# Batch norm of the edges: most records aggregated seven groups before the end

## Chip, cores and metric

The kernel runs on one core of a Trainium2 chip. The time is the device time of one execution in microseconds; a kernel's time is the median of its runs.

## What is computed

A layer of a graph network with 6250 nodes, 200000 edges sorted by target, and 128 channels, all in float32:

```python
h = relu(layernorm(x))
e = concat([h[src], edge_attr], 1) @ w1.T + b1          # 200000 x 128
e = elu(batchnorm(e, bn1_w, bn1_b))                     # over all edges
agg = segment_sum(e, dst, n) / maximum(count, 1)
y = concat([h, agg], 1) @ w2.T + b2
out = x + elu(batchnorm(y, bn2_w, bn2_b))
```

The batch norm over the edges needs the mean and the variance of all 200000 rows before any of them can go on.

## The kernel before

**Node stage.** VectorE, GpSimd and ScalarE make the layer norm of the nodes; TensorE multiplies it with the first half of w1; the product plus b1 is the table `p_table` in HBM. The indices are turned, and VectorE decides with `flag` whether the targets of each group of 512 edges span fewer than 48 nodes. Each engine's program holds both branches of what follows the gather stage, one for narrow and one for wide groups.

**Gather stage** (`turn_b` on each engine). An edge's value is the row of its source in `p_table` plus the edge's attributes times the second half of w1. A group is 512 edges (128 x 4); there are 390 whole groups and a tail of 80 x 4 edges, 391 in all. They run as one turn of 12, 31 turns in a hardware loop, and a last turn of 6 with the tail behind it: groups 0 to 383 are in the looped turns and the first one, groups 384 to 390 come after them. For each group

- SyncE loads attributes (three groups a load), and stores finished values to `z_edges`, three groups a store;
- GpSimd issues four indirect gathers (`gather`, L508) into one of twelve slots; a slot needs the product of twelve groups before;
- TensorE turns the next group's attributes (L648), counts edges per target with the hot matrix (`window_counts`, L669), and makes the product (`product`): weights times attributes (L657), then transposes of the gathered rows added on top (L660). It works in this order, so the counts of a group stand ahead of its product;
- ScalarE copies attributes (L831) and values (`keep_z`, L839) out of PSUM;
- VectorE makes the hot matrix of the group (`count_hot`, L989), adds the counts of the group before to the table (`add_counts`, L1006), and takes the statistics of the group before (`statistics`, L985): a record of six numbers (count, mean and sum of squares, twice) a group and channel in `stats`.

**Between the stages.** VectorE aggregates all 391 records into mean and variance (L1036). GpSimd adds eps and raises to -1/2 (L537, L539). VectorE makes the constants in `bn_constants` (L1026 to L1032): scale, mean times scale, bias minus that, and that plus one, each waiting for the step before. A signal (`bn1_ready`, L1038) releases GpSimd, which then loads the flag (L568), branches, and starts. SyncE in the meantime stores the tail's values (L394), loads its flag, and starts loading stored values (`load_z`, L409): the first two chunks of three groups need only the attribute slots to be free; the next two need every store to have landed and every statistic to be taken. Behind these four stands the copy of the counts through HBM (`invert_counts`, L415 and L417).

**Edge stage** (`turn_c`). GpSimd applies scale and bias to two groups at a time (`line_now`, L550); its first call needs chunk 0, its second chunks 0 and 1. TensorE turns the result (L699), ScalarE takes the exponent (L860), VectorE makes the elu (L1047), TensorE sums by target (L710), and the windows are added to the table. In the first turn, behind the third elu, VectorE inverts the counts (L1067 to L1071); SyncE's queue has the store and the reload of the inverse ahead of most loads of the second turn.

**Node stage.** Mean, second product, second batch norm (`bn_constants` again, behind L1182) and output.

What sets the order is the program text of each engine and the semaphores. The value of a whole group's record goes to:

```python
dve.bn_stats(stats[:, ds(n, 1), :].rearrange("p n f -> p (n f)"), z_buf[:, s % EB, 0:K * rows])
```

## Time and profile before

| | |
|---|---|
| median of 3 runs | 2611.65 us (2610.52 to 2614.74) |
| the profiled execution | 2615.37 us |
| its span in the trace | 2612.3 us |
| GpSimd busy | 1820.0 us (70% of the span) |
| TensorE busy (matmul) | 1809.7 us (69%) |
| VectorE busy | 962.4 us (37%) |
| granted TensorE clock, mean | 0.853 |

The rows come from the one profiled execution; all times count from the start of its span. Engines are named PE (TensorE matmul), PEld (its weight load), DVE (VectorE), ACT (ScalarE), POOL (GpSimd) and SPq (SyncE's queue). L550 is line 550 of the kernel. Busy shares are means over stages that have different limits; the chain of waits tells for each moment who was waited for.

### The profile page before, as it was taken

Reading aid. Unit: us, or ns where it says so; the run is one execution under the profiler, and the core shown is the slowest. Engines: PE = TensorE matmul, PEld = TensorE weight load, DVE = VectorE, ACT = ScalarE, POOL = GpSimd, SP = SyncE. Lnnn points to the kernel's source line nnn. Section 1 sums busy time; section 2 is a strip of 40 time slices with the busy share of each in tenths; the row PEclk is TensorE's granted clock in tenths of the full one; section 3 lists DMA queues with packets and bytes.
Section 4 is the critical chain, followed back from the end, with each engine's and each line's share of the span. In section 5 each row is a group of like instructions: output and inputs, shape, how many; then the busy total and the mean of one; then the engine's idle time right before and its main releaser. Section 6 shows DMA issues by size and latency. Waiting matters only on the chain.

```text
span 2612.3 us, 43469 instructions
## 1 busy us (share of the span) xinstructions
PE 1809.7 (69%) x12227; PEld 1333.4 (51%) x12227; DVE 962.4 (37%) x2151; ACT 767.7 (29%) x1282; POOL 1820.0 (70%) x1950
## 2 busy tenths in 40 slices
PE   5666666666666666666666666666666588888886
PEld 4444444444444444444444444444444477777773
DVE  5422222222222222222222222222222688888886
ACT  5222222222222222222222222222222355555554
POOL 4777777777777777777777777777777355555553
PEclk9888888788878878788878788878888799999997
DMA  5544444444444444444444444444444566666651
GB/s 159 164 161 152 156 160 151 158 154 154 160 149 160 159 150 161 149 159 161 148 160 156 152 161 149 160 154 154 160 149 139 192 211 211 212 212 215 208 175 50
DMA packets 163477, 424.84 MB, mean 163 GB/s; under 512 B 33512, under 2 KB 53502, under 8 KB 163451
## 3 DMA queue, kind: packets, MB, share of 16 engines
q1 hardware_dynamic: 112972, 321.73, 34.6%
q0 software_dynamic: 50048, 102.50, 14.7%
q10 hardware_dynamic: 432, 0.33, 0.0%
q8 instruction: 9, 0.15, 0.0%
q14 instruction: 16, 0.13, 0.0%
HBM read 315.57 MB, written 108.86 MB: 162 GB/s over the span
## 4 chain that ended last, share of the span: by engine, by line
POOL 54%; issue 23%; PE 10%; DVE 4%; ACT 4%; DVEq 2%; DMA 1%; POOLq 1%; SPq 1%; ACTq 0%
POOL edge_buf L508 51%; PE ps L699 5%; ACT edge_buf L860 3%; PE ps L710 3%; POOL edge_buf L550 2%; DVE edge_buf L1047 2%; DVEq L1058 2%; PE ps L720 1%; POOL idx_now L504 1%; DMA p_table<-edge_buf 1%; POOLq L52 0%; PE ps L772 0%; PE ps L773 0%; DVE bn_mv L1036 0%; PE ps L660 0%
## 5 line engine op out<-in xcount | busy, mean ns | idle before, releaser
L508 POOL DMA_INDIRECT edge_buf<-p_table,idx_now x1564 | 1490.9, 953 | 458.3 <-issue 443.1
L660 PEld LDWEIGHTS ps<-ident,edge_buf 128*128 128x128 f32 x3128 | 496.8, 237 | 1015.9 <-DMA edge_buf<-p_table,idx_now 979.5
L660 PE MATMUL ps<-ident,edge_buf 128*128 128x128 f32 x3128 | 556.6, 333 | 661.0 <-DMA edge_buf<-p_table,idx_now 660.7
L985 DVE BATCH_NORM_STATS2 stats<-edge_buf 128x512 f32 (+1 forms) x391 | 271.3, 694 | 1434.4 <-ACT edge_buf L839 1429.2
L839 ACT ACTIVATE edge_buf<-ps 128x512 f32<-128x512 f32 x391 | 233.3, 597 | 1498.4 <-PE ps L660 1498.4
L657 PE MATMUL ps<-edge_buf,wT 128*128 128x512 f32 (+1 forms) x782 | 542.7, 782 | 0.0
L550 POOL TENSOR_SCALAR edge_buf<-edge_buf,bn_k 128x1024 f32<-128x1024 f32 x196 | 262.3, 1339 | 238.1 <-PE ps L699 223.3
L648 PE MATMUL ps<-ident,edge_buf 128*128 128x128 f32 x1564 | 299.7, 326 | 0.6 <-DVE flag L973 0.6
L860 ACT ACTIVATE edge_buf<-ps,minus_one 128x1024 f32<-128x1024 f32 x196 | 217.9, 1112 | 222.7 <-PE ps L699 222.7
L1047 DVE SCALAR_TENSOR_TENSOR edge_buf<-edge_buf,ps 128x1024 f32<-128x1024 f32 x196 | 238.1, 1215 | 67.6 <-ACT edge_buf L860 67.6
L831 ACT ACTIVATE edge_buf<-ps 128x512 f32<-128x512 f32 x391 | 232.1, 594 | 29.2 <-PE ps L648 23.2
L710 PE MATMUL ps<-edge_buf,one_hot 128*64 128x128 f32 x3128 | 215.3, 280 | 33.6 <-DVE edge_buf L1047 33.3
L648 PEld LDWEIGHTS ps<-ident,edge_buf 128*128 128x128 f32 x1564 | 237.2, 172 | 0.8 <-issue 0.8
L699 PE MATMUL ps<-ident,edge_buf 128*128 128x128 f32 x1564 | 208.5, 277 | 27.2 <-POOL edge_buf L550 27.0
L710 PEld LDWEIGHTS ps<-edge_buf,one_hot 128*64 128x64 f32 x3128 | 167.8, 137 | 73.0 <-DVE edge_buf L1047 67.3
L699 PEld LDWEIGHTS ps<-ident,edge_buf 128*128 128x128 f32 x1564 | 174.6, 142 | 35.8 <-POOL edge_buf L550 18.8
L657 PEld LDWEIGHTS ps<-edge_buf,wT 128*128 128x128 f32 x782 | 148.4, 237 | 0.0
L989 DVE TENSOR_TENSOR hot_bf<-rel_dst,iota 128x192 bf16<-128x192 f32 x391 | 136.8, 350 | 0.0
L989 DVE TENSOR_TENSOR one_hot<-rel_dst,iota 128x384 f32<-128x384 f32 x196 | 133.9, 683 | 1.2 <-issue 1.2
L669 PEld LDWEIGHTS ps<-hot_bf,ones_bf 128*128 128x128 bf16 x1564 | 116.9, 112 | 27.2 <-DVE hot_bf L989 15.0
L669 PE MATMUL ps<-hot_bf,ones_bf 128*128 128x48 bf16 x1564 | 118.7, 199 | 14.8 <-DVE hot_bf L989 14.8
L1006 DVE TENSOR_TENSOR agg<-agg,ps 128x48 f32 x391 | 79.9, 204 | 63.1 <-issue 32.5
(85 smaller groups left out, 584.2 us busy)
## 6 DMA issues: line engine op xcount, KB each, us to landing
edge_buf<-in_edge_attr SPq DMA_DIRECT2D x130, 768.0 KB
z_edges<-edge_buf SPq DMA_DIRECT2D x130, 768.0 KB, 3.7
edge_buf<-z_edges SPq DMA_DIRECT2D x130, 768.0 KB, 4.2
edge_buf<-p_table,idx_now POOLq DMA_INDIRECT x1564, 2.5
p_table<-edge_buf SPq DMA_DIRECT2D x7, 448.0 KB, 3.0
agg<-inverse_counts SPq DMA_DIRECT2D x31, 101.0 KB, 4.3
out<-edge_buf SPq DMA_DIRECT2D x12, 256.0 KB, 2.3
x_sb<-in_x SPq DMA_DIRECT2D x1, 896.0 KB, 8.1
```

The source lines that it names most:

```text
L508: pool.indirect_dma_start(out=g_buf[0:rows, s, k * C:(k + 1) * C], out_offset=None, in_=p_dram[:, :], in_offset=bass.IndirectOffsetOnAxis( ...
L550: pool.tensor_scalar(f_buf[:, f:f + 2, :].rearrange("p a b -> p (a b)")[:, 0:cols], zi_buf[:, 2 * q:2 * q + 2, :].rearrange("p a b -> p (a ...
L648: last = pe.transpose(edge_bank[s % NPS][:, k * rows:(k + 1) * rows], e_buf[0:rows, s % EB, k * C:(k + 1) * C], ident[0:rows, 0:rows])
L657: pe.matmul(bank[:, 0:K * rows], wT[:, 1, :], t_buf[:, s % NPS, 0:K * rows], start=True, stop=False)
L660: last = pe.matmul(bank[:, k * rows:(k + 1) * rows], g_buf[0:rows, s, k * C:(k + 1) * C], ident[0:rows, 0:rows], start=False, stop=(k == K ...
L669: last = pe.matmul(win_bank[s % 2][:, 0:WIN], ones_bf[0:rows, :], hot_bf[0:rows, s % NPS, k, :], start=(k == 0), stop=(k == K - 1))
L699: last = pe.transpose(pair_bank[q % 2][0:rows, g, k * C:(k + 1) * C], f_buf[:, f + g, k * rows:(k + 1) * rows], ident[:, :])
L710: last = pe.matmul(ps[g * HALF:(g + 1) * HALF, 4 + q % 2, 0:C], one_hot[0:rows, q % NPS, g, k, :], m_buf[0:rows, q % NPS * 2 + g, k * C:(k ...
L860: act.activation(m_buf[0:rows, f:f + groups, :], ps[0:rows, b:b + groups, :], ACT.Exp, bias=minus_one[0:rows, 0:1]).then_inc(exp_ready, 1)
L985: dve.bn_stats(stats[:, ds(n, 1), :].rearrange("p n f -> p (n f)"), z_buf[:, s % EB, 0:K * rows]).then_inc(z_counted, 1)
L989: return dve.tensor_tensor(matrix, rel_dst[0:rows, ds(n, groups), :].rearrange("p n k -> p (n k)").unsqueeze(2).to_broadcast([rows, groups ...
L1047: dve.scalar_tensor_tensor(out=edges, in0=edges, scalar=1.0, in1=ps[0:rows, b:b + groups, :], op0=ALU.min, op1=ALU.max).then_inc(elu_ready, 1)
```

## The change

Records of groups 0 to 383 stay in `stats`, which now has just these. `late_stats` holds three numbers and then the seven last records. In the last turn, behind the statistics of group 384, VectorE aggregates `stats` into mean and variance, and turns them into a record of three numbers (count 196608, mean, count times variance). Behind the tail's statistics it aggregates the 45 numbers of `late_stats`. The constants are made in two steps: scale, and mean times scale minus (bias + 1), computed ahead; what used it with a plus now subtracts it. GpSimd loads the flag before it waits for the constants. The second batch norm takes the same two steps and two more that depend on them alone.

```diff
-        stats = sb("stats", [P, GROUPS, 6])
+        stats = sb("stats", [P, LOOPED, 6])
+        late_stats = sb("late_stats", [P, 3 + 6 * (GROUPS - LOOPED)])
+        bias_1 = sb("bias_1", [P, 2])
...
-                                   bn_k[:, 1:2], bn_k[:, 4:5], ALU.mult, ALU.add).then_inc(lin_ready, 1)
+                                   bn_k[:, 1:2], bn_k[:, 4:5], ALU.mult, ALU.subtract).then_inc(lin_ready, 1)
...
             pool.wait_ge(flag_ready, 1)
-            pool.wait_ge(bn1_ready, 1)
             wide = pool.value_load(flag[0:1, 0:1], min_val=0, max_val=N)
             with pool.If(wide < WIN):
+                pool.wait_ge(bn1_ready, 1)
                 pool.wait_ge(z_ready, GROUPS)
...
+                if isinstance(n, int) and n >= LOOPED:
+                    own = late_stats[:, 3 + 6 * (n - LOOPED):9 + 6 * (n - LOOPED)]
+                else:
+                    own = stats[:, ds(n, 1), :].rearrange("p n f -> p (n f)")
+                dve.bn_stats(own, z_buf[:, s % EB, 0:K * rows]).then_inc(z_counted, 1)
+
+            def gather_looped():
+
+                dve.wait_ge(z_counted, LOOPED)
+                dve.memset(late_stats[:, 0:1], float(LOOPED * GE)).then_inc(late_step, 1)
+                dve.bn_aggr(late_stats[:, 1:3], stats[:, :, :].rearrange("p n f -> p (n f)")).then_inc(late_step, 1)
+                dve.wait_ge(late_step, 2)
+                dve.tensor_scalar(late_stats[:, 2:3], late_stats[:, 2:3], float(LOOPED * GE), None, ALU.mult).then_inc(late_step, 1)
...
                         statistics(before, slot, P)
+                    if isinstance(it, int) and it == TURNS and s == 1:
+                        gather_looped()
...
-            def bn_constants(mv, k, weight, bias, first, root):
-
-                dve.wait_ge(bn_root, root)
+            def bn_scale(mv, k, weight, bias, first):
+
+                dve.wait_ge(bn_step, first + 3)
                 dve.tensor_tensor(k[:, 1:2], k[:, 0:1], weight, ALU.mult).then_inc(bn_step, 1)
-                dve.wait_ge(bn_step, first + 1)
-                dve.tensor_tensor(k[:, 2:3], mv[:, 0:1], k[:, 1:2], ALU.mult).then_inc(bn_step, 1)
-                dve.wait_ge(bn_step, first + 2)
-                dve.tensor_tensor(k[:, 3:4], bias, k[:, 2:3], ALU.subtract).then_inc(bn_step, 1)
-                dve.wait_ge(bn_step, first + 3)
-                dve.tensor_scalar(k[:, 4:5], k[:, 3:4], 1.0, None, ALU.add).then_inc(bn_step, 1)
                 dve.wait_ge(bn_step, first + 4)
-
+                dve.scalar_tensor_tensor(out=k[:, 4:5], in0=mv[:, 0:1], scalar=k[:, 1:2], in1=bias,
+                                         op0=ALU.mult, op1=ALU.subtract).then_inc(bn_step, 1)
+
+            dve.tensor_scalar(bias_1[:, 0:1], vecs[:, 1:2], 1.0, None, ALU.add).then_inc(late_step, 1)
+            dve.wait_ge(late_step, 4)
             dve.wait_ge(z_counted, GROUPS)
-            dve.bn_aggr(bn_mv[:, :], stats[:, :, :].rearrange("p n f -> p (n f)")).then_inc(bn_step, 1)
-            bn_constants(bn_mv, bn_k, vecs[:, 0:1], vecs[:, 1:2], 1, 2)
+            dve.bn_aggr(bn_mv[:, :], late_stats[:, :]).then_inc(bn_step, 1)
+            bn_scale(bn_mv, bn_k, vecs[:, 0:1], bias_1[:, 0:1], 0)
+            dve.wait_ge(bn_step, 5)
             dve.engine_nop().then_inc(bn1_ready, 1)
...
-                    bn_constants(bn2_mv, bn2_k, vecs[:, 3:4], vecs[:, 4:5], 6, 4)
+                    bn_scale(bn2_mv, bn2_k, vecs[:, 3:4], vecs[:, 4:5], 5)
+                    dve.wait_ge(bn_step, 10)
+                    dve.tensor_scalar(bn2_k[:, 3:4], bn2_k[:, 4:5], -1.0, None, ALU.mult).then_inc(bn_step, 1)
+                    dve.tensor_scalar(bn2_k[:, 2:3], bn2_k[:, 4:5], -1.0, 1.0, ALU.mult, ALU.add).then_inc(bn_step, 1)
+                    dve.wait_ge(bn_step, 12)
```

VectorE in the last turn, before: from the statistics of group 384 to the hot matrix two groups on (`edge_buf` holds the values, `agg` the table of counts, `base_row` where a group's window lies in it).

```order
L985 BN_STATS stats<-edge_buf 128x6 [waits z_saved]
L989 TENSOR_TENSOR hot_bf<-rel_dst,iota 128x192 [waits cnt_ready]
L1002 TENSOR_LOAD base_row
L1002 ISA x2
L1006 ISA [waits cnt_added,cnt_ready]
L1006 TENSOR_TENSOR agg<-agg,ps 128x48
L985 BN_STATS stats<-edge_buf 128x6 [waits z_saved]
```

And with the change:

```order
L994 BN_STATS late_stats<-edge_buf 128x6 [waits z_saved]
L999 MEMSET late_stats 128x1 [waits z_counted]
L1000 BN_AGGR late_stats<-stats 128x2
L1002 TENSOR_SCALAR late_stats<-late_stats 128x1 [waits late_step]
L1006 TENSOR_TENSOR hot_bf<-rel_dst,iota 128x192 [waits cnt_ready]
L1019 TENSOR_LOAD base_row
L1019 ISA x2
L1023 ISA [waits cnt_added,cnt_ready]
L1023 TENSOR_TENSOR agg<-agg,ps 128x48
L994 BN_STATS late_stats<-edge_buf 128x6 [waits z_saved]
```

Three instructions stand between the statistics of group 384 and the hot matrix of group 386.

VectorE between the stages, before: from the tail's statistics to the branch.

```order
L985 BN_STATS stats<-edge_buf 128x6 [waits z_saved]
L1036 BN_AGGR bn_mv<-stats 128x2 [waits z_counted]
L1026 TENSOR_TENSOR bn_k<-bn_k,vecs 128x1 [waits bn_root]
L1028 TENSOR_TENSOR bn_k<-bn_mv,bn_k 128x1 [waits bn_step]
L1030 TENSOR_TENSOR bn_k<-vecs,bn_k 128x1 [waits bn_step]
L1032 TENSOR_SCALAR bn_k<-bn_k 128x1 [waits bn_step]
L1038 ISA [waits bn_step]
L1089 TENSOR_LOAD flag
L1089 ISA x2
```

And with the change:

```order
L994 BN_STATS late_stats<-edge_buf 128x6 [waits z_saved]
L1050 TENSOR_SCALAR bias<-vecs 128x1
L1053 BN_AGGR bn_mv<-late_stats 128x2 [waits z_counted,late_step]
L1045 TENSOR_TENSOR bn_k<-bn_k,vecs 128x1 [waits bn_step]
L1047 SCALAR_TENSOR_TENSOR bn_k<-bn_mv,bn_k,bias 128x1 [waits bn_step]
L1056 ISA [waits bn_step]
L1107 TENSOR_LOAD flag
L1107 ISA x2
```

The aggregate reads another tile and waits for a bias computed just ahead of it; two of the four constants' steps are gone.

GpSimd between the stages, before: from the tail's gathers to the first line of the edge stage.

```order
L508 DMA edge_buf<-p_table,idx_now 80x128 x3
L537 TENSOR_SCALAR bn_k<-bn_mv 128x1 [waits bn_step]
L539 TENSOR_TENSOR bn_k<-bn_k,minus_half 128x1 [waits bn_root]
L568 TENSOR_LOAD flag [waits bn1_ready,flag_ready]
L568 ISA x2
L569 COMPARE_AND_BRANCH
L550 TENSOR_SCALAR edge_buf<-edge_buf,bn_k 128x1024 [waits z_in0,z_ready]
```

And with the change:

```order
L512 DMA edge_buf<-p_table,idx_now 80x128 x3
L541 TENSOR_SCALAR bn_k<-bn_mv 128x1 [waits bn_step]
L543 TENSOR_TENSOR bn_k<-bn_k,minus_half 128x1 [waits bn_step]
L571 TENSOR_LOAD flag [waits flag_ready]
L571 ISA x2
L572 COMPARE_AND_BRANCH
L554 TENSOR_SCALAR edge_buf<-edge_buf,bn_k 128x1024 [waits z_in0,z_ready,bn1_ready]
```

The flag's load no longer waits for the constants; the first line does.

## Rows read from the trace of the kernel before

**Rows 1.** The page: the chain that ended last by line; the costliest group.

```profile
POOL edge_buf L508 51%; PE ps L699 5%; ACT edge_buf L860 3%; PE ps L710 3%; POOL edge_buf L550 2%; DVE edge_buf L1047 2%; DVEq L1058 2%; PE ps L720 1%; POOL idx_now L504 1%; DMA p_table<-edge_buf 1%; POOLq L52 0%; PE ps L772 0%; PE ps L773 0%; DVE bn_mv L1036 0%; PE ps L660 0%
...
L508 POOL DMA_INDIRECT edge_buf<-p_table,idx_now x1564 | 1490.9, 953 | 458.3 <-issue 443.1
```

**Rows 2.** Chain of waits between the stages: start us, us, what.

```profile
2029.90 2.01 PE ps L660 x8
...
2032.93 10.75 DVE bn_mv L1036
...
2043.77 0.26 POOL bn_k L537
...
2044.10 0.59 POOL bn_k L539
...
2044.72 0.17 DVE bn_k L1026
...
2045.30 0.16 DVE bn_k L1032
...
2045.61 0.51 POOLq L568
...
2046.65 1.60 POOL edge_buf L550
```

**Rows 3.** Loads by line and time: issues (ns, start), landing; last bytes of the counts.

```profile
L409 SPq DMA_DIRECT2D edge_buf<-z_edges x1: 347/347/347, 2034.2 to 2034.2; - x1
...
DMA to landing us min/median/max: 4.2/4.2/4.2
...
L409 SPq DMA_DIRECT2D edge_buf<-z_edges x1: 429/429/429, 2034.6 to 2034.6; - x1
...
DMA to landing us min/median/max: 5.7/5.7/5.7
...
2045.09 0.23 SPq L417 DMA_DIRECT2D src_idx<-counts  x1
...
2047.25:2047.50 0.25, 0.00 (x0) 0.00 (x0) 0.00 (x0) 0.00 (x0) 0.25 (x1) 0.50 0.14 36
```

**Rows 4.** The aggregates of both batch norms, by tile: ns min/median/max, start, shapes.

```profile
L1036 DVE BATCH_NORM_AGGREGATE bn_mv<-stats x1: 10744/10744/10744, 2032.9 to 2032.9; 128x2 f32<-128x2346 f32 x1
...
L1182 DVE BATCH_NORM_AGGREGATE bn_mv<-stats x1: 507/507/507, 2585.4 to 2585.4; 128x2 f32<-128x78 f32 x1
```

**Rows 5.** Timeline of the last seven groups; a window with its granted clock.

```profile
2001.80 0.69 DVE L985 BATCH_NORM_STATS2 stats<-edge_buf 128x6 f32<-128x512 f32 x1 [4.96 <-ACT edge_buf L839]
...
2002.41 0.34 DVE L989 TENSOR_TENSOR hot_bf<-rel_dst,iota 128x192 bf16<-128x192 f32 x1
...
2007.05 0.44 PEld L669 LDWEIGHTS ps<-hot_bf,ones_bf 128*128 128x128 bf16 x4
...
2023.98 1.16 PE L660 MATMUL ps<-ident,edge_buf 128*128 128x128 f32 x8 [2.41 <-DMA edge_buf<-p_table,idx_now]
...
2030.00:2031.00 1.00, 1.00 (x5) 1.00 (x6) 0.00 (x0) 0.00 (x0) 0.00 (x0) 0.50 0.00 0
```

**Rows 6.** Timeline of the stage's start; the gathers beside the memset, by line.

```profile
67.60 11.15 DVE L976 MEMSET agg<- 128x13312 f32 x1 [2.72 <-issue]
...
80.98 2.06 PE L657 MATMUL ps<-edge_buf,wT 128*128 128x512 f32 x2
...
82.83 1.92 PE L660 MATMUL ps<-ident,edge_buf 128*128 128x128 f32 x8
...
85.58 1.47 PE L657 MATMUL ps<-edge_buf,wT 128*128 128x512 f32 x2
...
88.32 1.10 PE L657 MATMUL ps<-edge_buf,wT 128*128 128x512 f32 x2
...
L508 POOL DMA_INDIRECT edge_buf<-p_table,idx_now x10: 940/944/972, 67.1 to 78.4; - x10
```

**Rows 7.** Timeline of the second stage's first turn, VectorE.

```profile
2057.16 0.25 DVE L1067 TENSOR_SCALAR src_idx<-src_idx 31x202 f32<-31x202 f32 x1
```

More of the change, by code:

```diff
@@ L76, in gnn_kernel @@
     assert TURNS >= 3 and SHORT == EB and FULL % H == 0
+    LOOPED = TURNS * U
     TAIL_ROWS = (E - FULL * GE) // K
@@ L229, in gnn_kernel @@
         bn_step = sem("bn_step")
-        bn_root = sem("bn_root")
+        late_step = sem("late_step")
         bn1_ready = sem("bn1_ready")
@@ L247, in gnn_kernel @@
         slow_in = sem("slow_in")
+        slow_bias = sem("slow_bias")
         slow_exp = sem("slow_exp")
@@ L591, in _ @@
             pool.wait_ge(bn_step, 6)
[L592 to L594 removed]
+            pool.tensor_scalar(bn2_k[:, 0:1], bn2_mv[:, 1:2], BN_EPS, None, ALU.add).then_inc(bn_step, 1)
+            pool.wait_ge(bn_step, 7)
+            pool.tensor_tensor(bn2_k[:, 0:1], bn2_k[:, 0:1], minus_half[:, 0:1], ALU.pow).then_inc(bn_step, 1)
         @block.tensor
@@ L909, in node_exponent @@
                 act.activation(node_buf[:, s, 0:cols], hT[:, ds(n * CH, cols)], ACT.Identity,
-                               bias=bn2_k[:, 4:5], scale=bn2_k[:, 1:2]).then_inc(ylin_ready, 1)
+                               bias=bn2_k[:, 2:3], scale=bn2_k[:, 1:2]).then_inc(ylin_ready, 1)
             node_chunks(act, keep_y)
@@ L984, in statistics @@
                 dve.wait_ge(z_saved, n + 1)
-                dve.bn_stats(stats[:, ds(n, 1), :].rearrange("p n f -> p (n f)"), z_buf[:, s % EB, 0:K * rows]).then_inc(z_counted, 1)
+                if isinstance(n, int) and n >= LOOPED:
[9 more added lines that the diff above has]
+                dve.tensor_scalar(late_stats[:, 2:3], late_stats[:, 2:3], float(LOOPED * GE), None, ALU.mult).then_inc(late_step, 1)
             def hot(matrix, n, groups, rows):
@@ L1110, in slow_group @@
                     dve.wait_ge(slow_turned, n + 1)
-                    dve.tensor_scalar(line, e_buf[:, 0, 0:K * rows], bn_k[:, 1:2], bn_k[:, 4:5], ALU.mult, ALU.add).then_inc(slow_lin, 1)
+                    dve.tensor_scalar(line, e_buf[:, 0, 0:K * rows], bn_k[:, 1:2], bn_k[:, 4:5], ALU.mult, ALU.subtract).then_inc(slow_lin, 1)
                     dve.wait_ge(slow_lin, n + 1)
```

11 lines of the change are left out of this document (5 added, 6 removed).

## Prediction, made before the changed kernel ran

> **What bounds the kernel now.** I read the page first, then the chain of waits around the end of the gather stage, then the landings of the first loads behind it, and last the two places where VectorE is held up while gathers run.
>
> The page shows one engine on the path: GpSimd, with 1564 gathers of 953 ns and about as much issue between them, is half of the chain [rows 1]. The stage ends when the last gather has landed; nothing in the change alters how many gathers there are. What the change touches is the stretch between the stages. The chain there has no parallel branch in it [rows 2]: TensorE transposes the last group (2029.90), ScalarE saves it, VectorE takes its statistics, then the aggregate of all 391 records runs 10.75 us from 2032.93, GpSimd adds eps and takes the root, VectorE makes the scale and the three constants behind it (2044.72 to 2045.46), GpSimd loads the flag, and its first line of the second stage starts at 2046.65. From 2032.93 that is 13.72 us in which nothing else is on the chain.
>
> What runs beside it is the load of the stored edges. SyncE issues the first chunk at 2034.2 and it lands 4.2 us later, so at 2038.4; the second is issued at 2034.6 and lands 5.7 us later, at 2040.3 [rows 3]. GpSimd's first line needs the first chunk, its second line both. Both are long there before 2046.65, so this wait is invisible now. That is the number on which the prediction turns.
>
> **The change, part by part.**
>
> *Aggregate.* An aggregate's time goes with what it reads: 507 ns for 78 numbers, 10744 ns for 2346 [rows 4], so 4.51 ns a number. The last aggregate now reads 3 + 6 x 7 = 45 numbers: 0.51 - 33 x 0.0045 = 0.36 us, at most 0.51 us (the row of 78). The early one reads 384 x 6 = 2304: 10.74 - 42 x 0.0045 = 10.55 us. On the chain between the stages the aggregate falls from 10.75 to 0.36 us.
>
> *New work on the chain.* The bias plus one is computed behind the statistics of the tail group and is waited for: one small operation, 0.16 us with 0.03 us of hand-over as the constants' rows have it [rows 2], so +0.19 us. Two of the four constants' steps go: 2 x 0.19 us off. The flag's load (0.82 us from 2045.61, with the branch) no longer stands behind the constants, but GpSimd does it while VectorE makes them.
>
> *When the constants are there.* 2032.93 + 0.19 (bias) + 0.36 (aggregate) + 0.09 + 0.26 + 0.07 + 0.59 (eps, root) = 2034.49; VectorE's two steps with hand-overs end at 2034.87, the signal is out by 2034.95; GpSimd's flag takes from 2034.5 to about 2035.4. GpSimd could start its line at about 2035.5, which would be 11.15 us earlier.
>
> *What is late next.* The first chunk lands at 2038.4. So the first line starts at 2038.4 + 0.05 = 2038.45, and the gain is 2046.65 - 2038.45 = **8.2 us**, not 11.15. The steps of bias, constants and flag are thus worth nothing here: about 3 us of waiting for the load cover them all. The second line could start 1.6 us later, at 2040.05, and waits for the second chunk until 2040.35; the eight transposes of the first line keep TensorE for about 2 us (eight took 2.01 at the lower clock [rows 2]), until past 2042, so these 0.3 us cost nothing.
>
> *The next hurdle.* In the first turn VectorE inverts the counts (L1067 at 2057.16, 10.51 us behind the first line's start [rows 7]), and the loads of the next turn stand in SyncE's queue behind that result. The inversion would come at 2048.96. It needs the counts, whose load is issued at 2045.09 and whose last bytes move before 2047.5 [rows 3]; the change doesn't touch this copy, which lies behind the four chunks. I take it that it is there by 2048, 1 us early; were it 1.5 us later than that, 0.5 us of the gain would be lost, and if it were earlier nothing changes. From there on everything is released from the inversion, so it moves as a whole.
>
> *The early aggregate.* It is put behind the statistics of group 384 (2001.80) and ahead of the hot matrix of group 386 (2002.41) [rows 5]. Behind it on VectorE stand that matrix, the count additions and the statistics. Who waits: TensorE, whose counts of group 386 came at 2007.05 and stand ahead of that group's product. With memset (0.15, as small operations have it in [rows 2]), aggregate (10.55) and multiply (0.2) the matrix comes at 2013.3 and TensorE goes on at 2013.7, 6.6 us late. GpSimd waits for nobody here: its gathers have twelve slots and need the products of groups up to 378, long done. So the question is only whether TensorE has caught up when the last gather lands. The profile holds the same case: at the start VectorE is kept by an 11.15 us memset, TensorE waits, and its products then start at 80.98, 85.58 and 88.32 [rows 6], so 4.60 us for the first group and 2.74 us for the next, where GpSimd's four gathers for a group take 5.0 us (0.95 and 0.3 of issue each [rows 1]). From 2013.7: counts, then the product of 386 at 2014.05, 387 at 2018.65, 388 at 2021.4, 389 at 2024.1 (its gather was there at 2023.98 before [rows 5]); 389 is through by about 2026.5 against 2025.14, and the tail's product, up to its wait for the gather, by 2027.9. The last gather lands at 2029.86. Slack about 2 us: cost 0.
>
> *Its bounds.* If TensorE kept the first pace of 4.6 us all along, the tail's product would start at 2032.45; its first part took 1.85 us for 512 columns (80.98 to 82.83 [rows 6]), so 1.16 us for the tail's 320, and with 2.0 us of transposes it would end at 2035.6, 3.7 us late. The other way: the last 8 transposes took 2.01 us at a granted clock of 0.50, and those of group 389, after a shorter idle time, 1.16 us though they are larger [rows 2, 5]. TensorE will be idle for a shorter time before the tail than before, so they may run at the higher clock: up to 0.85 us more gain. I take 0, since 2 us of idle time remain.
>
> *Second batch norm.* One of four dependent steps falls away, and the last two stand beside each other without a wait between: where before 4 x 0.19 us passed (the same steps as in [rows 2]) it is about 0.65 us, an estimate. 0.1 us gained.
>
> *The rest.* The semaphores' names, the sign of the bias and the work in the branch for wide groups cost nothing: the branch isn't taken (the lines of L550 run [rows 2], and only the branch for narrow groups has them).
>
> **Sum.** 8.2 + 0.1 = 8.3 us. The profiled execution took 2615.37 us (span 2612.3), so it would be 2607.1; the median of the runs is 3.7 us lower, 2611.65, and the predicted time is 2611.65 - 8.3 = **2603.3 us**. A measurement of this kernel can tell about 0.2%, 5.2 us, from no change.
>
> **The rivals.**
>
> *The whole wait goes.* The load of the first chunk turns out not to hold GpSimd, and it starts at 2035.5: 11.15 + 0.1, so 2600.4 us. For it: the landing is read from the profile of an execution in which nobody waited for it. Against it: the second chunk of the same size lands 1.9 us behind the first though it was issued 0.4 us behind it, as pieces that follow one another would [rows 3]. Chance 0.06.
>
> *TensorE doesn't catch up.* The first pace holds to the end (the bound above), 3.7 us are given back: 8.3 - 3.7 = 4.6, so 2607.1 us. For it: the granted clock is at its lower level in parts of this stretch. Against it: after the memset of the start it rose within one group. Chance 0.08.
>
> *GpSimd is stopped by the early aggregate: slower.* If VectorE's aggregate kept GpSimd from issuing gathers for its 10.5 us, the last gather would land 10.5 us later, and GpSimd is the bound there. It decides as soon as more than 8.3 us of gathering are lost; at 10.5 the time is 2611.65 - 8.3 + 10.5 = 2613.9 us. Against it: beside the memset of 11.15 us ten gathers took 940 to 972 ns, as everywhere [rows 6]. For it: a memset reads nothing, and no long aggregate has run beside gathers in this trace. The Trainium skill (SBUF — State Buffer, "Who interferes with whom") says that a VectorE instruction in a two-port mode holds the port pair that it shares with GpSimd to its end, so that descriptors can't be written; by that rule, if the aggregate were such an instruction, the time would be this rival's. No row here shows which kind it is. Chance 0.05.
>
> *Something that no row shows* (the runs' scatter, another phase of the clock in the second stage) moves the result by more than the sum's bounds: 0.01.
>
> **How the numbers follow.** The forecast has 0.80 and lies between 2601 and 2605.5: up to 0.85 from the clock on the fast side, 0.5 from the counts and some from the clock's phase on the slow side, and 1.5 us of scatter of a median of three. The range goes from the first rival (2600.4 less 0.4 of scatter) to the second (2607.1 plus 0.3): 2600.0 to 2607.4; the third lies outside. Faster by over 0.2% means below 2606.4: 0.77 of the 0.80, and 0.06 of the first rival, 0.83. Within 0.2%: the second rival, most of the third, 0.03 of the forecast, 0.15. Slower: 0.02.
>
> **What would show it.** Right: the last aggregate under 0.5 us and an early one of 10.5 us starting near 2002.5; GpSimd's first line released by the load of the edges and not by the constants, some 6 us after the tail's statistics; gathers at 944 ns with no gap beside the early aggregate; TensorE waiting some 6 us for the hot matrix of group 386 and then products every 2.4 to 2.8 us; the last group's transposes starting when its gather lands. Wrong: the first line starting with the constants (first rival); the tail's product starting later than its gather (second); a gap or stretched gathers on GpSimd (third); the inversion of counts waiting for their load, which would cap the gain.

## The result, and the profile after

The change is slower: 2868.29 us, median of 4 runs (2864.85 to 2870.31), against 2613.19 us (2610.52 to 2615.74) for the kernel before in as many runs. The ratio is 1.0975, with a 95% interval of 1.0956 to 1.0994. The forecast was 2603.3 us in a range of 2600.0 to 2607.4.

The page of the changed kernel: span, busy time by engine, and GpSimd in 40 slices.

```profile
span 2866.0 us, 43471 instructions
...
PE 1864.1 (65%) x12227; PEld 1364.5 (48%) x12227; DVE 951.2 (33%) x2153; ACT 763.4 (27%) x1282; POOL 2320.3 (81%) x1950
...
POOL 4777777777777777777777777777799999999994
```

GpSimd's busy time went from 1820.0 to 2320.3 us, and the slices show where: full from the start of the edge stage on. TensorE has the same 12227 instructions as before and VectorE two more. The gathers are as before (951 ns each, 953 then [rows 1]).

The line of the edge stage, by line, before and then after (count, ns min/median/max, first and last start, shapes):

```profile
L550 POOL TENSOR_SCALAR edge_buf<-edge_buf,bn_k x196: 607/1261/1599, 2046.6 to 2544.5; 128x1024 f32<-128x1024 f32 x195, 128x320 f32<-128x320 f32 x1
```

```profile
L554 POOL TENSOR_SCALAR edge_buf<-edge_buf,bn_k x196: 1527/3914/4184, 2035.8 to 2801.4; 128x1024 f32<-128x1024 f32 x195, 128x320 f32<-128x320 f32 x1
```

The same 196 instructions on the same 128 x 1024 elements take 3914 ns in the middle instead of 1261. Between the first and the last of them lie 497.9 us before and 765.6 us after: a start every 2.55 us, then every 3.93 us. Ten turns' worth of the stage, from 2200 to 2353 us, before and after (busy us and instructions by engine, granted clock, DMA share, GB/s):

```profile
2200.00:2353.00 153.00, 136.22 (x1503) 110.29 (x1504) 125.82 (x241) 81.22 (x122) 80.76 (x61) 1.00 0.64 213
```

```profile
2200.00:2353.00 153.00, 97.89 (x975) 76.41 (x975) 78.93 (x157) 51.80 (x78) 153.00 (x40) 0.96 0.42 138
```

Before, TensorE is busy for 136 of 153 us, VectorE for 126 and GpSimd for 81; after, GpSimd for all 153 and TensorE for 98. So before, the pace came from TensorE and from VectorE, whose results it waits for in what is left; after, it comes from GpSimd. All that the change did to this instruction is its second operation, add turned into subtract.

What lies ahead of the stage went much as forecast. The timeline of the last seven groups (start us, us, engine, line):

```profile
2000.34 10.55 DVE L1000 BATCH_NORM_AGGREGATE late_stats<-stats 128x2 f32<-128x2304 f32 x1
...
2011.40 0.34 PE L673 MATMUL ps<-hot_bf,ones_bf 128*128 128x48 bf16 x4 [7.78 <-DVE hot_bf L1006]
...
2011.57 2.06 PE L661 MATMUL ps<-edge_buf,wT 128*128 128x512 f32 x2
...
2016.17 1.11 PE L661 MATMUL ps<-edge_buf,wT 128*128 128x512 f32 x2
...
2018.55 1.10 PE L661 MATMUL ps<-edge_buf,wT 128*128 128x512 f32 x2
...
2020.76 1.10 PE L661 MATMUL ps<-edge_buf,wT 128*128 128x512 f32 x2
...
2022.70 0.79 PE L661 MATMUL ps<-edge_buf,wT 128*128 128x320 f32 x2
...
2027.06 2.00 PE L664 MATMUL ps<-ident,edge_buf 80*128 80x80 f32 x8 [3.57 <-DMA edge_buf<-p_table,idx_now]
```

The early aggregate takes 10.55 us from 2000.34. TensorE waits 7.8 us for the hot matrix of group 386, goes on at 2011.40, and its products start at 2011.57, 2016.17, 2018.55 and 2020.76: 4.60, 2.38 and 2.21 us apart. The tail's product starts at 2022.70 and its transposes wait until 2027.06 for the gather, 3.6 us of idle time. Before, the wait at this place was 3.41 us (the number in the bracket):

```profile
2029.90 2.00 PE L660 MATMUL ps<-ident,edge_buf 80*128 80x80 f32 x8 [3.41 <-DMA edge_buf<-p_table,idx_now]
```

The gathers beside the aggregate, by line:

```profile
L512 POOL DMA_INDIRECT edge_buf<-p_table,idx_now x9: 940/944/972, 2000.6 to 2010.7; - x9
```

They take 940 to 972 ns, to the nanosecond what they took beside the memset [rows 6].

The timeline between the stages:

```profile
2030.16 0.36 DVE L1053 BATCH_NORM_AGGREGATE bn_mv<-late_stats 128x2 f32<-128x45 f32 x1
...
2031.39 2.13 SPq L413 DMA_DIRECT2D edge_buf<-z_edges  x4
...
2031.76 0.22 DVE L1047 SCALAR_TENSOR_TENSOR bn_k<-bn_mv,bn_k,bias 128x1 f32<-128x1 f32 x1
...
2035.77 26.67 POOL L554 TENSOR_SCALAR edge_buf<-edge_buf,bn_k 128x1024 f32<-128x1024 f32 x7 [4.24 <-DMA edge_buf<-z_edges]
```

The last aggregate takes 0.36 us (10.74 before [rows 4]), the constants are made at 2031.98, and GpSimd stands idle for 4.24 us until the first chunk, issued at 2031.39, has landed. From the end of the tail's transposes to the first line it is 6.71 us; before it was 14.74 [rows 2]. So 8.0 us were gained there (8.2 forecast), and 267.7 us were lost in the stage behind it (765.6 less 497.9). Another 2.8 us come off because the gather stage ended earlier in this execution, and 3.2 us behind the start of the last line; 267.7 less 8.0, 2.8 and 3.2 makes the 253.7 us between the two spans.

### The profile page after: what moved, and what is told of

The parts are those of the page before. It is cut to its first block, busy times and chain, and to the rows that moved or that the text cites. A ratio compares the mean times of both kernels' runs of the same rounds, so it can differ in the third digit from the quotient of the medians.

```text
span 2866.0 us, 43471 instructions
## 1 busy us (share of the span) xinstructions
PE 1864.1 (65%) x12227; PEld 1364.5 (48%) x12227; DVE 951.2 (33%) x2153; ACT 763.4 (27%) x1282; POOL 2320.3 (81%) x1950
## 4 chain that ended last, share of the span: by engine, by line
POOL 56%; issue 37%; PE 2%; DMA 1%; DVE 1%; POOLq 1%; ACT 1%; SPq 1%; DVEq 0%; ACTq 0%
POOL edge_buf L512 47%; POOL edge_buf L554 9%; POOL idx_now L508 1%; DMA p_table<-edge_buf 1%; PE ps L776 0%; POOLq L52 0%; PE ps L777 0%; DMA edge_buf<-z_edges 0%; PE ps L664 0%; PE ps L661 0%; POOLq L508 0%; DVE edge_buf L938 0%; ACT edge_buf L912 0%; SPq L338 0%; SPq L347 0%
## 5 line engine op out<-in xcount | busy, mean ns | idle before, releaser
L664 PE MATMUL ps<-ident,edge_buf 128*128 128x128 f32 x3128 | 560.2, 335 | 643.4 <-DMA edge_buf<-p_table,idx_now 643.2
L554 POOL TENSOR_SCALAR edge_buf<-edge_buf,bn_k 128x1024 f32<-128x1024 f32 x196 | 765.7, 3920 | 5.6 <-DMA edge_buf<-z_edges 4.2
L703 PE MATMUL ps<-ident,edge_buf 128*128 128x128 f32 x1564 | 224.0, 289 | 285.3 <-POOL edge_buf L554 285.3
L652 PE MATMUL ps<-ident,edge_buf 128*128 128x128 f32 x1564 | 299.0, 326 | 0.6 <-DVE flag L978 0.6
L714 PE MATMUL ps<-edge_buf,one_hot 128*64 128x128 f32 x3128 | 230.3, 293 | 0.7 <-DVE edge_buf L1065 0.7
L714 PEld LDWEIGHTS ps<-edge_buf,one_hot 128*64 128x64 f32 x3128 | 180.1, 144 | 34.6 <-issue 33.5
L1006 DVE TENSOR_TENSOR one_hot<-rel_dst,iota 128x384 f32<-128x384 f32 x196 | 113.0, 576 | 1.2 <-issue 1.2
```

The lines of the kernel that those rows point to most:

```text
L554: pool.tensor_scalar(f_buf[:, f:f + 2, :].rearrange("p a b -> p (a b)")[:, 0:cols], zi_buf[:, 2 * q:2 * q + 2, :].rearrange("p a b -> p (a ...
L652: last = pe.transpose(edge_bank[s % NPS][:, k * rows:(k + 1) * rows], e_buf[0:rows, s % EB, k * C:(k + 1) * C], ident[0:rows, 0:rows])
L664: last = pe.matmul(bank[:, k * rows:(k + 1) * rows], g_buf[0:rows, s, k * C:(k + 1) * C], ident[0:rows, 0:rows], start=False, stop=(k == K ...
L703: last = pe.transpose(pair_bank[q % 2][0:rows, g, k * C:(k + 1) * C], f_buf[:, f + g, k * rows:(k + 1) * rows], ident[:, :])
L714: last = pe.matmul(ps[g * HALF:(g + 1) * HALF, 4 + q % 2, 0:C], one_hot[0:rows, q % NPS, g, k, :], m_buf[0:rows, q % NPS * 2 + g, k * C:(k ...
L1006: return dve.tensor_tensor(matrix, rel_dst[0:rows, ds(n, groups), :].rearrange("p n k -> p (n k)").unsqueeze(2).to_broadcast([rows, groups ...
```

## The experiments

Times are medians; ratios are to the kernel before in the same call, with their 95% intervals. The gap is the time from the end of the tail's transposes to GpSimd's first line, read from the chain of each profile, or from its timeline where the chain leaves the first line out (v1). The kernel before had a median of 2611.3 to 2617.2 us from call to call, so the ratios can be compared between rows and the times only roughly.

| kernel | time us | ratio | gap us |
|---|---|---|---|
| the change | 2868.29 | 1.0975 (1.0956 to 1.0994) | 6.71 |
| e1_add_back | 2606.28 | 0.9966 (0.9953 to 0.9979) | 6.71 |
| e2_subtract_alone | 2879.18 | 1.1007 (1.0989 to 1.1025) | 14.92 |
| e3_early_only | 2604.61 | 0.9959 (0.9945 to 0.9973) | 6.74 |
| e4_twice | 2613.77 | 0.9983 (0.9974 to 0.9993) | 7.19 |
| e5_constants_only | 2615.64 | 0.9997 (0.9987 to 1.0007) | 13.65 |
| t1_scale_only | 2670.95 | 1.0222 (1.0203 to 1.0240) | |
| v1_add_short | 2603.29 | 0.9968 (0.9957 to 0.9980) | 6.81 |
| v2_two_chunks | 2610.17 | 0.9971 (0.9962 to 0.9981) | 3.15 |
| v3_one_chunk | 2602.34 | 0.9958 (0.9945 to 0.9972) | 3.13 |
| v5_after_gather | 2604.47 | 0.9966 (0.9952 to 0.9979) | 3.14 |

### The operation, put back and taken alone

e1 keeps the change and gives GpSimd's line its add again, on a constant of the other sign:

```diff
-                                   bn_k[:, 1:2], bn_k[:, 4:5], ALU.mult, ALU.subtract).then_inc(lin_ready, 1)
+                                   bn_k[:, 1:2], bn_k[:, 2:3], ALU.mult, ALU.add).then_inc(lin_ready, 1)
...
             dve.wait_ge(bn_step, 5)
+            dve.tensor_scalar(bn_k[:, 2:3], bn_k[:, 4:5], -1.0, None, ALU.mult).then_inc(late_step, 1)
+            dve.wait_ge(late_step, 5)
```

> Theory: the whole loss is GpSimd's line, whose second operation is subtract instead of add: 196 calls of 3.92 us in the trace after, against 1.34 us before. With add again, and the rest of the change kept, a call takes 1.26 us in the middle as before and the time is the one forecast for the change, 2603 to 2606 us (8.3 us below the kernel before, at most 0.2 us less for the extra step). Rival: something else of the change slows GpSimd in the edge stage (another bank or address of the constants, the flag's load ahead of the wait): a call stays near 3.9 us and the time near 2868 us.

e2 is the kernel before with the line as multiply and subtract, and one more step for the negated constant:

```diff
-                                   bn_k[:, 1:2], bn_k[:, 4:5], ALU.mult, ALU.add).then_inc(lin_ready, 1)
+                                   bn_k[:, 1:2], bn_k[:, 5:6], ALU.mult, ALU.subtract).then_inc(lin_ready, 1)
...
+            dve.tensor_scalar(bn_k[:, 5:6], bn_k[:, 4:5], -1.0, None, ALU.mult).then_inc(neg_step, 1)
+            dve.wait_ge(neg_step, 1)
             dve.engine_nop().then_inc(bn1_ready, 1)
```

> The kernel before with one edit, the line as multiply and subtract on a negated constant. Theory: a call takes 3.8 to 3.9 us; the edge stage goes at 196 x 3.8 = 745 us instead of some 500, and the time is that of the change plus the 8 us that its other edits save, 2874 to 2879 us. Rival: the operation alone costs nothing, the time stays within 2 us of before.

The line in e1's profile, then in e2's:

```profile
L554 POOL TENSOR_SCALAR edge_buf<-edge_buf,bn_k x196: 690/1258/1598, 2035.8 to 2532.4; 128x1024 f32<-128x1024 f32 x195, 128x320 f32<-128x320 f32 x1
```

```profile
L551 POOL TENSOR_SCALAR edge_buf<-edge_buf,bn_k x196: 1432/3908/4214, 2043.2 to 2809.2; 128x1024 f32<-128x1024 f32 x195, 128x320 f32<-128x320 f32 x1
```

Both went as the theory has it. With add the call takes 1258 ns and the kernel is 9.2 us faster than the one before (0.9966); with subtract alone the call takes 3908 ns and the kernel is 263.7 us slower. The operation carries the whole loss, and the rest of the change none of it. (The 2603 to 2606 us expected of e1 were reckoned from a kernel before at 2611.65; in this call that stood at 2615.49.)

### What GpSimd charges for a tensor_scalar

m1 and m2 are the kernel before with a row of operations at its very end, where GpSimd is the last engine to work. Beside the first nine of m1, up to 2608 us, and the first seven of m2, up to 2612 us, the other engines still finish the node stage; beside the rest nothing else runs. Each stands there twice, waiting for the one ahead of it:

```python
pool.tensor_scalar(form_out, form_in, bn_k[:, 1:2], bn_k[:, 4:5], ALU.mult, ALU.subtract).then_inc(form_done, 1)
```

> The kernel before with 26 operations of GpSimd at its very end, each twice, on 128 x 1024 float32 in SBUF, one after the other: tensor_scalar with two columns as scalars (mult add, mult subtract, subtract mult, add mult, mult max, mult mult), with two constants (mult add, mult subtract), with one column (mult; subtract; add), then subtract max and mult add again. Nothing else runs beside most of them, so contention is out. Theory A (the pair mult and add has a fast form of its own): mult add 1.2 us, every other pair 3.5 us or more. Theory B (subtract is slow, wherever it stands): every form with subtract is slow, the single subtract too, and the others take 1.2 us. Theory C (contention with VectorE made it slow): all forms alike here, 1.2 us.

> As m1, other forms of GpSimd's tensor_scalar on 128 x 1024 float32. m1 gave 1.20 us for mult add, add mult and mult mult with columns, 3.8 us and more for every pair with subtract or max, 2.85 us for one operation alone with a column. Theory (fast where both operations are of mult and add, and both are there): add add 1.2; mult by a column with add of 0.0, and mult by 1.0 with add of a column 1.2 or less; one operation alone with a constant 2.5 to 2.9, subtract no dearer than mult or add; mult min, subtract add and mult subtract with one column 3.6 or more. Sizes 128 and 512: if the price is per element, mult subtract takes 0.5 and 1.9 us and mult add 0.2 and 0.6; if it is a fixed start of 2.6 us, it stays above 2.7 at 128. tensor_tensor subtract and add: the same price for both.

m1, the second of each pair, by line in the order of the expectation (L604 mult subtract, L616 mult max, L620 mult mult, L624 and L628 mult add and mult subtract with two constants, L632 one mult, L636 one subtract, L648 the last mult add):

```profile
2592.57 3.91 POOL L604 TENSOR_SCALAR edge_buf<-edge_buf,bn_k 128x1024 f32<-128x1024 f32 x1
...
2611.89 3.78 POOL L616 TENSOR_SCALAR edge_buf<-edge_buf,bn_k 128x1024 f32<-128x1024 f32 x1
...
2617.07 1.20 POOL L620 TENSOR_SCALAR edge_buf<-edge_buf,bn_k 128x1024 f32<-128x1024 f32 x1
...
2619.49 1.05 POOL L624 TENSOR_SCALAR edge_buf<-edge_buf 128x1024 f32<-128x1024 f32 x1
...
2624.34 3.63 POOL L628 TENSOR_SCALAR edge_buf<-edge_buf 128x1024 f32<-128x1024 f32 x1
...
2631.02 2.84 POOL L632 TENSOR_SCALAR edge_buf<-edge_buf,bn_k 128x1024 f32<-128x1024 f32 x1
...
2636.90 2.84 POOL L636 TENSOR_SCALAR edge_buf<-edge_buf,bn_k 128x1024 f32<-128x1024 f32 x1
...
2654.80 1.20 POOL L648 TENSOR_SCALAR edge_buf<-edge_buf,bn_k 128x1024 f32<-128x1024 f32 x1
```

Who works beside them from 2612 us on (busy us and instructions of TensorE, its weight load, VectorE, ScalarE, GpSimd; clock, DMA share, GB/s):

```profile
2612.00:2660.00 48.00, 0.00 (x0) 0.00 (x0) 0.00 (x0) 0.00 (x0) 42.47 (x17) 0.50 0.00 0
```

m2, timeline, one of each (L600 add add, L616 mult by a column with add of 0.0, L624 mult by a constant with subtract of a column, L636 and L640 mult add and mult subtract on 128 columns, L644 and L648 on 512):

```profile
2594.01 3.80 POOL L600 TENSOR_SCALAR edge_buf<-edge_buf,bn_k 128x1024 f32<-128x1024 f32 x1
...
2616.52 1.12 POOL L616 TENSOR_SCALAR edge_buf<-edge_buf,bn_k 128x1024 f32<-128x1024 f32 x1
...
2624.00 3.71 POOL L624 TENSOR_SCALAR edge_buf<-edge_buf,bn_k 128x1024 f32<-128x1024 f32 x1
...
2643.91 0.45 POOL L636 TENSOR_SCALAR edge_buf<-edge_buf,bn_k 128x128 f32<-128x128 f32 x1
...
2645.37 0.80 POOL L640 TENSOR_SCALAR edge_buf<-edge_buf,bn_k 128x128 f32<-128x128 f32 x1
...
2647.14 0.77 POOL L644 TENSOR_SCALAR edge_buf<-edge_buf,bn_k 128x512 f32<-128x512 f32 x1
...
2650.18 2.08 POOL L648 TENSOR_SCALAR edge_buf<-edge_buf,bn_k 128x512 f32<-128x512 f32 x1
```

Theory C falls. The column form of mult subtract (3.91 us at 2592.57) still had the other engines beside it, but with nobody beside them mult subtract takes 3.63 us with two constants and 3.71 with a constant and a column (L624 of m2), and mult add takes 1.20 us alone as in company. Theory B falls: one subtract (2.84) costs no more than one mult (2.84), and mult max (3.78) is as slow as mult subtract.

Theory A stands, but not with the set that I gave. In m1 I had named mult add alone; add mult and mult mult are as fast (1.20 us each). In m2 I had taken any pair of mult and add to be fast; **add add is not** (3.80 us, beside the other engines, as add mult was measured too). And a single operation is slower (2.77 to 2.86 us) than a fast pair: mult by a column with an add of 0.0 takes 1.12 us.

The price grows with the columns: from 128 to 512 mult add goes from 0.45 to 0.77 us and mult subtract from 0.80 to 2.08 us, 0.83 and 3.3 ns a column. A fixed start of 2.6 us is out; both carry a small one of some 0.35 us, which I had left out of the sizes that I expected. In tensor_tensor, subtract and add both take 1.89 us; one subtract of a constant takes 2.77 us as one mult does. Why some pairs are fast and others not, these runs don't show.

The Trainium skill (GPSIMD Engine Reference, "Engine selection") says of elementwise work on GpSimd that with one input it runs at roughly line rate. Three pairs agree (1.20 us for 1024 columns, and mult add 1.05 with constants, beside 1.22 us of VectorE's elu instruction on as many); a single operation (2.77 us) and the other pairs tried (3.6 to 4.1 us) don't.

### How much a call may cost

t1 is the kernel before with the bias left out of the edges' batch norm, so that its output is not the layer's; it is there for its time alone:

```diff
-                                   bn_k[:, 1:2], bn_k[:, 4:5], ALU.mult, ALU.add).then_inc(lin_ready, 1)
+                                   bn_k[:, 1:2], None, ALU.mult).then_inc(lin_ready, 1)
```

> The kernel before with GpSimd's line as one multiplication by the scale; the bias is left out of the edges' batch norm. m1 gave 2.85 us for this form alone, less arithmetic than multiply and add at 1.20 us. In the kernel before, a line starts every 2.55 us (2046.6 to 2544.5 for 196) and TensorE sets that pace. Theory (the stage goes at 196 times the larger of TensorE's 2.55 us and GpSimd's call with 0.02 to 0.1 us between calls): 2.85 to 2.95 us a call, the stage 60 to 80 us longer, 2673 to 2695 us. Rival (only the pairs that need a second, slower operation are slow in the kernel; fewer operations are never slower): 1.3 us or less a call, the time of before.

The line in its profile:

```profile
L550 POOL TENSOR_SCALAR edge_buf<-edge_buf,bn_k x196: 1397/3007/3262, 2048.2 to 2606.1; 128x1024 f32<-128x1024 f32 x195, 128x320 f32<-128x320 f32 x1
```

Half the arithmetic makes the kernel 2.2% slower, 58 us in the ratio. A line starts every 2.86 us (557.9 us for 195) against 2.55: 60 us more for the stage, the lower end of the 60 to 80 that I expected; the time of 2670.95 us lies 2 us under its range, and the call's 3.01 us over the 2.85 to 2.95. (The rows of this line overlap a little, 3.01 us long with a start every 2.86; the pace is the surer number.) With the change (3.93) and the kernel before there are three points on the same rule: the stage goes at the slower of the 2.55 us that TensorE and VectorE take for two groups and GpSimd's call. The 1.26 us call had 1.3 us to spare; subtract asked for 2.65 us more and 1.37 of it showed, 195 times.

### Where the 8 us between the stages come from

e3 is the kernel before with the early aggregate alone (the `stats` and `late_stats` of the change, `gather_looped`, and the last aggregate over `late_stats`); the four steps of the constants and the flag's place are as before.

```diff
                         statistics(before, slot, P)
+                    if isinstance(it, int) and it == TURNS and s == 1:
+                        gather_looped()
...
-            dve.bn_aggr(bn_mv[:, :], stats[:, :, :].rearrange("p n f -> p (n f)")).then_inc(bn_step, 1)
+            dve.bn_aggr(bn_mv[:, :], late_stats[:, :]).then_inc(bn_step, 1)
```

> The kernel before with the early aggregate alone: old four steps of the constants, flag loaded behind them, add. Theory (the load of the first chunk sets the start): the constants come at 2032.93 + 0.36 + 0.09 + 0.92 + 0.76 + 0.1 and the flag 1.1 us later, about 2036.3, still ahead of the chunk at 2038.4, so all of the 8.2 us is there without the other edits: 2604 to 2607 us. Rival (the constants set the start): 10.4 us gained, below 2602.5 us. Second rival (the steps of the constants carry a part): gain under 7 us.

e5 is the other half: constants and flag as in e1, all 391 records aggregated at the end.

```diff
-            dve.bn_aggr(bn_mv[:, :], late_stats[:, :]).then_inc(bn_step, 1)
+            dve.bn_aggr(bn_mv[:, :], stats[:, :, :].rearrange("p n f -> p (n f)")).then_inc(bn_step, 1)
```

> The changed constants and the flag's place alone, all 391 records aggregated at the end as before, add on GpSimd (with its extra step). Read from the profile: from the end of the tail's transposes to GpSimd's first line, 14.75 us before and 6.7 us in e1 and e3. Here nothing covers these steps, since the constants come 4 us behind the chunk: bias +0.19, two steps fewer -0.38, one extra +0.19, flag ahead -1.0; 13.6 to 13.9 us, about 1 us gained. Rival (the flag's load can't run ahead of the wait): 14.7 us.

e3 has the whole gain (0.9959, gap 6.74 us) and e5 none that can be told in the time (0.9997). Its profile shows what the steps are worth when no load covers them. The chain of e5 between the stages:

```profile
2041.64 0.51 POOLq L571
2042.15 0.12 POOL bn_k L543
...
2043.07 1.21 POOL edge_buf L554
```

The flag's load on GpSimd's queue (L571, 0.51 us) runs inside the root (L543), and the gap is 13.65 us as against 14.74: 1.1 us, inside 13.6 to 13.9. In e1 and e3 this vanishes behind the first chunk. e3 in its chain:

```profile
2031.20 4.25 DMA edge_buf<-z_edges
...
2035.62 1.21 POOL edge_buf L553
```

The line starts 0.17 us behind the landing of a load that took 4.25 us from its issue, whatever the constants do. The interval of e3's ratio is a gain of 7 to 14 us: it excludes the second rival, under 7 us, and not the first, 10.4 us. The gap of 6.74 us excludes the first, since 10.4 us less than 14.74 would have left 4.3.

v1 makes the constant with the right sign in two steps and the bias ahead of time, which shortens what e1 had made longer:

```diff
+            dve.tensor_scalar(bn_k[:, 3:4], bn_mv[:, 0:1], -1.0, None, ALU.mult).then_inc(late_step, 1)
...
+            dve.scalar_tensor_tensor(out=bn_k[:, 4:5], in0=bn_k[:, 3:4], scalar=bn_k[:, 1:2], in1=bias_1[:, 0:1],
+                                     op0=ALU.mult, op1=ALU.add).then_inc(bn_step, 1)
```

> The change with add on GpSimd and the constant made with its sign in two steps (v2 without its early loads). Theory (the landing of the first chunk sets the first line): nothing is gained over e1, the first line starts 6.6 to 6.8 us behind the tail's transposes as there, ratio 0.995 to 0.998 to the kernel before. Rival (the constants matter): 6.3 us or less.

Gap 6.81 us, ratio 0.9968: nothing, as expected.

### How well the early aggregate is hidden

e4 is e1 with the early aggregate done twice:

```diff
+                dve.bn_aggr(bias_1[:, 0:2], stats[:, :, :].rearrange("p n f -> p (n f)")).then_inc(late_step, 1)
                 dve.bn_aggr(late_stats[:, 1:3], stats[:, :, :].rearrange("p n f -> p (n f)")).then_inc(late_step, 1)
```

> e1 with the early aggregate done twice, one behind the other, the first into a scratch pair. In e1's and the changed kernel's traces TensorE is idle for 3.6 us before the tail's transposes (2023.5 to 2027.06). Theory (the early aggregate is hidden by that slack alone): the second 10.55 us use it up, and the tail's transposes end 10.55 - 3.6 = 7.0 us late; the time is e1's plus 6 to 8 us, and TensorE no longer waits for the last gather. Rival 1 (it is hidden altogether, GpSimd's gathers are the bound whatever VectorE does): e1's time within 1.5 us. Rival 2 (the aggregate holds gathers up): gathers longer than 1.2 us beside it and more than 8 us added.

GpSimd's last gather in e4's timeline, and the chain from the second aggregate to the tail's transposes:

```profile
2027.08 0.90 POOL L512 DMA_INDIRECT edge_buf<-p_table,idx_now  x1 [0.30 <-issue]
```

```profile
2014.28 10.51 DVE late_stats L1001
...
2025.28 0.34 PE ps L673 x4
...
2037.86 0.87 PE ps L664 x8
```

The wait for the last gather is gone and TensorE, which waited 19 us for the hot matrix, is on the chain from 2025.28 on. In this execution the whole gather stage ran later: GpSimd issues its last gather at 2027.08 here and at 2023.35 in e1. From there to the end of the tail's transposes it is 11.65 us (2038.73) against 5.76 (2029.11), so 5.9 us late where I had worked out 7.0 (6.4 us late at GpSimd's first line). The difference is in the transposes themselves, which took 0.87 us here and 2.01 in e1: with no idle time ahead of them they ran at the higher clock, granted in full here and at 0.50 in e1 from 2028 to 2029. The window of e4:

```profile
2037.70:2038.70 1.00, 1.00 (x9) 0.86 (x7) 0.77 (x2) 0.07 (x1) 0.00 (x0) 1.00 0.13 55
```

The ratios (0.9983 and 0.9966, from two calls) differ by 4.4 us with some 4 us of uncertainty, which doesn't tell 6 to 8 us from less; rival 1, under 1.5 us, is excluded by the profile. So is rival 2: the gathers from 2002 to 2026 us, beside the two aggregates, took 900 to 973 ns. The slack of 3.6 us hides the early aggregate, and a second one isn't hidden.

### Loading the first chunks sooner

v2 adds to v1 that SyncE issues the first two chunks ahead of its store of groups 387 to 389:

```diff
+            sp.wait_ge(e_turned, GROUPS)
...
+            soon = sp.value_load(flag[0:1, 0:1], min_val=0, max_val=N)
+            with sp.If(soon < WIN):
+                for c in range(2):
+                    sp.dma_start(zi_buf[:, c * H:(c + 1) * H, :].rearrange("p a b -> p (a b)"),
+                                 z_dram[ds(c, 1), :, :].rearrange("n p f -> (n p) f")).then_inc(z_in[c], 16)
+            store_z(TURNS, n_tail - 1)
```

> e1 with two more edits: the constant made with the sign for add in two steps (the mean negated while GpSimd takes the root, the bias ahead), and SyncE loading its flag and issuing the first two chunks once the tail's attributes are turned, ahead of its store of groups 387 to 389. Theory (the chunk's landing sets the first line): the chunks are there by 2027, and the constants set the start, 3.1 to 3.6 us behind the tail's transposes instead of 6.7: 3 us below e1 and e3, if the last gathers land as before. Rival: the 1.5 MB of early loads move beside the tail's gathers and the store behind them, and the last gather lands 1 to 3.7 us later, which takes it all back. Second rival: the inversion of the counts, now 3 us earlier, waits for their load.

v3 has `range(1)`:

> v2 with only the first chunk issued early. In v2 the last gather took 6.98 us to land against 3.7 us in e1, 3.3 us late, with 1.5 MB of loads beside it. Theory (bytes in front of the gather delay it): half the bytes, a gather of 5.0 to 5.6 us, 1.3 to 1.9 us late, against 3.5 us that the gap shrinks: 1.5 to 2 us below v1 in the profile, at the edge of what can be told. Rival (any early load costs the same): 6.5 us or more to land, no gain over v1.

v5 has the two chunks behind the store, once the last gather has landed (`sp.wait_ge(g_in[SHORT], 16 * K * (TURNS + 1))`), ahead of the tail's store:

> v1 with the first two chunks issued when the last gather has landed and ahead of the tail's store. Theory: nothing is in front of the gather, which lands in 3.5 to 3.8 us as in v1; the chunk is issued 4.4 us earlier and lands with the constants; the first line starts 3.1 to 4.3 us behind the tail's transposes instead of 6.7: 2.4 to 3.5 us below v1, ratio about 0.9955. Rival: the tail's store and chunks 2 and 3 now stand behind 1.5 MB, the lines that need them (fourth to sixth) or the inversion of the counts wait, and 2 us or more are given back by the inversion.

The last gather's wait in the chains of v2 and v3, and that wait and the counts' way in the chain of v5:

```profile
2025.94 6.98 DMA edge_buf<-p_table,idx_now
```

```profile
2024.42 4.20 DMA edge_buf<-p_table,idx_now
```

```profile
2024.95 4.65 DMA edge_buf<-p_table,idx_now
...
2037.57 6.28 DMA counts<-agg
...
2043.87 3.04 DMA src_idx<-counts
...
2046.93 0.26 DVE src_idx L1103
```

In all three the gap falls to 3.1 us, set by the constants, as expected. Each gives it back elsewhere. In v2 the last gather takes 6.98 us instead of 3.5 to 3.8: the first rival. In v3 it takes 4.20, less than the 5.0 to 5.6 of my rule by bytes, but the second line then waits for the second chunk. In v5 no early load is in front of the gather, and yet it takes 4.65 us, where I had expected 3.5 to 3.8 and v3 has 4.20. So 4.20 us is no sign of a delay by the load: only the 6.98 of v2 stands clear of what the gather does by itself, and my rule by bytes is not shown. Also in v5 the counts' copy stands behind the loads, and their inversion waits for it: from the tail's transposes to the inversion it is 15.3 us, with 3.1 of gap, where e1 has 16.9 with 6.7. v3 (0.9958) and e3 (0.9959) are the lowest ratios, and none of e1, e3, v1, v2, v3 and v5 can be told from another; all are faster than the kernel before, by 0.3 to 0.4%. The 3.5 us less of gap, expected as 1.5 to 3.5 us of time in v2, v3 and v5, showed in none of them.

## Why the prediction was wrong

**The step that failed** is in *The rest*: "the sign of the bias" costs nothing. The reason given there, that the branch isn't taken, covers the work in the wide branch; for the sign there is none. The sum kept the line's duration from its row before, though the edit changes the second operation. The runs showed 3.91 us in place of 1.26 (e1, e2), a price of the form itself (m1), 196 times on an engine that had 1.3 us a call to spare (t1). The sum lacked a term of 267.7 us. No rival had it either: the one on the slow side let GpSimd lose time to VectorE, and the gathers beside the aggregate show that it lost none. A slower kernel had been given a chance of 0.02.

**The rest held, with small misses in size.** The last aggregate: 0.36 us worked out, 0.36 measured; the early one 10.55 and 10.55. The first line released by the first chunk: shown by e3, e5 and v1; 8.2 us worked out, 8.0 in the changed kernel. Bias, constants and flag worth nothing under the load's cover: shown (e3 against e1), and 1.1 us without the cover (e5). TensorE catching up before the last gather: yes, at 4.60, 2.38 and 2.21 us a group for 4.6 and 2.75 assumed, so with 3.6 us of slack where I had 2. Gathers untouched: yes. The second batch norm: 2.27 us from the start of its aggregate to ScalarE's first use of the constants, in the changed kernel and in e1, against 2.34 before; 0.07 us for 0.1 assumed. The second line, whose wait for the second chunk was to cost nothing, starts 1.9 to 2.5 us behind the first in e1, e3 and v1; in the changed kernel and in v1 it is on the chain. With the line's add left alone, the forecast of 2603.3 us is 8.3 us below its base; e1 came out 9.2 and e3 10.9 us below theirs.

**The inversion of the counts**, which I took to come 10.5 us behind the first line, came 10.1 us behind it in e1 and v2, 11.0 in e3, 11.9 in v1 and 12.1 to 12.2 in v3 and v5; it waits for its copy only in v5. What spread it is mostly TensorE's clock. When the first line starts the granted clock is 0.50; it rises to 1.00 some 4.7 us later in e1, 7.4 in e3, 9.3 in v3 and 9.8 in v1. The stretch from the first line to the inversion, in e1 and then in v1:

```profile
2035.82:2045.94 10.12, 7.99 (x65) 6.61 (x65) 4.52 (x5) 3.94 (x6) 7.28 (x6) 0.77 0.50 205
```

```profile
2035.50:2047.38 11.88, 10.04 (x65) 8.23 (x65) 4.90 (x5) 3.90 (x5) 7.24 (x6) 0.59 0.43 173
```

The same 65 matmuls take 7.99 us at a mean of 0.77 and 10.04 us at 0.59. This 2 us is as large as what v1 to v5 were after, and the prediction had only "some" for it. What makes the clock rise sooner in one execution than in another stays open.

## What to carry to other kernels

A duration in a profile belongs to the instruction with its operations, and the row that names it doesn't print them; where an edit changes an operation, even add to subtract with the sign moved into the constant, the old duration is no evidence; here it was off by a factor of three. Look for such edits in what repeats: 2.6 us more in one instruction would be a thousandth of this kernel; in each of 196 calls they made it 10% slower. And when a long wait is taken out, find what is already in flight behind it: here it was the first chunk's load, which landed 6.5 us after the tail's transposes whatever the constants did, and it made two of the three edits (the constants' steps and the flag's place) worthless.

## What the runs showed of the hardware

- GpSimd's tensor_scalar on 128 x 1024 float32: 1.20 us for mult add, add mult and mult mult with column scalars (1.05 for mult add with constants), 2.77 to 2.86 us for one operation alone, 3.6 to 4.1 us for the other pairs tried: mult subtract, subtract mult, mult max, mult min, add add, subtract add, subtract max.
- Adding zero makes a multiplication by a column faster: 1.12 us for mult with add of 0.0, 2.84 us for mult alone.
- VectorE's aggregate of 128 x 2304 (10.55 us) doesn't touch GpSimd's gathers: nine beside it took 940 to 972 ns, and those beside two of them in a row (e4) 900 to 973.
- With 1.5 MB of loads issued ahead of it the last gather landed 6.98 us after its issue (v2, one trace); without them it took 3.45 to 4.65 us (the 4.65 in v5). Half of these loads ahead (v3, 4.20 us) can't be told from none.
- TensorE's eight transposes of the tail took 2.01 us at a granted clock of 0.50 (e1) and 0.87 us at 1.00 (e4).
